# First layer of a two-layer image kernel: the next image's GroupNorm statistics taken by ScalarE as shifted sums, with the order of ScalarE's evacuations and the PSUM banks of the 1x1 convolution changed

## The chip, the cores and the metric

One core of a Trainium2 chip runs the whole program. The metric is the device time of one execution in microseconds (us). All data is float32.

## The reference, cut to what matters

The input is x of shape 8 x 192 x 128 x 128. Two layers follow one another; only the first is touched by the change.

```
# layer 0
x = x + attention(groupnorm(x))        # groupnorm: 32 groups of 6 channels, over 6*128*128 elements
  qkv  = 1x1 conv (192 -> 576), then depthwise 3x3 conv with zero padding
  attn = softmax over 48x48 per head of normalize(q) . normalize(k)^T * temperature   (4 heads)
  out  = 1x1 conv (192 -> 192) of attn . v
# layer 1
x = x + likelihood(groupnorm(x))       # four small per-channel layers with tanh, then sigmoids
```

The normalisation of an image needs mean and variance of each channel over all 16384 pixels before its first 1x1 convolution: the group's rstd scales the weights (`ws_a`, `ws_b`) and its mean gives a bias.

## The kernel before

**Tiling.** The 192 channels lie as 128 (`xa`, `sxa`, `yxa`: "a" part, 1024 columns a block) and 64 channels folded twice over the partitions (`xb`, `sxb`, `yxb`: "b" part, 512 columns a block). An image is 16 blocks of 8 rows (1024 pixels). The program text calls a block (j, s) with j from 0 to 7 and s 0 or 1; below, "slot (j,s)" is the stretch in which TensorE starts on that block. Everything is double buffered by s.

**One slot on TensorE (PE)**, in program order: `conv1x1` (five results k = 0 to 4 of 128 output channels each; k = 0 is the folded 64 channels of v, k = 1 to 4 are q, k and v tiles t = 0 to 3), `conv_tile4` (the depthwise taps of the folded tile), `proj` (attention output and projection for a block of the image before), `taps_of_3` (seven of nine depthwise taps of tile 3), and `tg`: transposes of the previous block's tiles 0 to 2 and the gram matmuls of q and k, in eight chunks. PSUM has 8 banks: conv1x1 uses two pairs, banks 0,1 and 2,3, in turn (`cs`); `taps_of_3` writes banks 0,1; `proj` writes banks 2,3 and 4 (`T4O`, shared with conv_tile4); the transposes use banks 5,6 and the gram matmuls bank 7.

**One slot on ScalarE (ACT)**, in program order: copy the two halo rows into `pbuf` and `p4` (L719, L720), evacuate the five results of conv1x1 with a bias (L733 for k = 0, L746 for the others), and after k = 1, 2, 3 start the depthwise accumulator with the centre tap (L752); evacuate conv_tile4 (L758); square the previous block for the norms (L666, each with an accumulated sum); evacuate taps_of_3 (`d3_evac_of`, L679 to L681); and evacuate the eight chunks of transposes (`evac_transposed`, L673). At some slots small steps are inserted: `norm_sqrt` and `attn_exp` of the attention in slot (0,1), `group_sqrt` of the GroupNorm in slots (7,0) and (7,1).

**One slot on VectorE (DVE)**: 24 depthwise taps (L1387, three tiles, eight taps each), the projection's residual add (L1357, L1360) with its statistics (L1337, L1340), two last taps of tile 3 (L1402), and between these two, `x_stats`: three `bn_stats` (L1337 twice, L1340 once) over a block of the **next** image, loaded apart into `sxa`, `sxb`. In slot (7,0) it takes two blocks, then `bn_aggr` over all sets gives `mv`, from which `group_means` on PE, `square_means` and `spread` on DVE and `group_sqrt` on ACT give the next image's scale.

**Queues.** SP issues all loads and stores in one order written out by hand (`turn`): load for the convolution, load for the statistics (waits until the block two before is taken, `st_done`), loads for the projection, then the stores of the previous block.

**Images.** Image 0 has no projection, image 1 has one from slot (1,0), images 2 to 6 are one loop body, image 7 has no next image. After image 7 a tail finishes the projections; then the second layer runs.

Of the kernel before, what the change touches and what calls it, by code (L numbers as in the profile page):

```python
# [71 lines left out]
def build(nc, x, wqkv, wdw, wproj, temp, grp, ident_in, diag_in, par, out):  # L72
# [6 lines left out]
    with ctx:  # L79
# [34 lines left out]
        sy_bs = [sb0("sy_bs_a", [CA, 2 * NBLK, 6]), sb0("sy_bs_b", [2 * CB, NBLK, 6])]  # L114
        mv = sb0("mv", [128, 2, 2])
# [73 lines left out]
        st_done = sem("st_done")  # L189
        c1_ready, evac_done = sem("c1_ready"), sem("evac_done")  # L190
# [451 lines left out]
        def _(act):  # L642
# [39 lines left out]

            def norm_sqrt(b):
                act.wait_ge(A["n2"], b + 1)
                nc.scalar.activation(nrm[:, 1, 0:ND], nrm[:, 0, 0:ND], ACT.Sqrt).then_inc(A["n"], 1)
# [8 lines left out]
            def image(b, y0, y1, has_next):  # L694
# [9 lines left out]
                for t in range(NT):  # L704
                    nc.scalar.activation(pbuf[:, 0, t, 1, 1:1 + W], ps[:, 2, t * W:t * W + W], ACT.Identity, bias=bias[:, t:t + 1])
                nc.scalar.activation(p4[64:128, 0, 0, 1:1 + W], ps[64:128, 3, 0:W], ACT.Identity,
                                     bias=bias[64:128, 4:5]).then_inc(evac_done, 1)

                def step(j, s, first=False, last=False, normed=None):
# [7 lines left out]
                    if not first:  # L717
                        act.wait_ge(evac_done, seq)
                        nc.scalar.activation(pbuf[:, s, :, 0:2, :], pbuf[:, 1 - s, :, RB:RB + 2, :], ACT.Copy)  # L719
                        nc.scalar.activation(p4[:, s, 0, :], p4[:, 1 - s, RB // 2, :], ACT.Copy)  # L720
                    if last:

                        nc.scalar.activation(pbuf[:, s, :, RB + 1, :], zt[:, :].rearrange("p (t w) -> p t w", w=PW), ACT.Copy)
                        nc.scalar.activation(p4[64:128, s, RB // 2, :], zt[64:128, 0:PW], ACT.Copy)
                    rows = RB - 1 if last else RB
                    for k in range(5):
                        cs = k % 2
                        src = c1set(cs).rearrange("p a (r w) -> p (a r) w", w=W)
                        act.wait_ge(c1_ready, seq + k + 1)
                        if k == 0:  # L730
# [12 lines left out]
                            parity(0, 0, 2, 2).then_inc(evac_done, 1)  # L743
                        else:
# [19 lines left out]
                d3_evac_of(b, 0, 0)  # L764
                if past:
                    evac_transposed(b - 1, HB - 1, 1)
                step(0, 1, normed=b - 1 if past else None)
                squares(b, 0, 0)
                d3_evac_of(b, 0, 1)
                if past:  # L770
                    attn_exp(b - 1)
                evac_transposed(b, 0, 0)

                def slots_of(j):
# [5 lines left out]
                    squares(b, j, 0)  # L780
                    d3_evac_of(b, j, 1)
                    evac_transposed(b, j, 0)
# [4 lines left out]
                squares(b, J - 1, 1)  # L787
                if y0:
                    group_sqrt(gy, gsy, b - 2)
                d3_evac_of(b, J, 0)  # L790
                evac_transposed(b, J - 1, 1)
# [6 lines left out]
                d3_evac_of(b, J, 1)  # L798
                if has_next:
                    bias_of(b + 1)  # L800
                evac_transposed(b, J, 0)

# [87 lines left out]
        def _(pe):  # L890
# [88 lines left out]
            def first_row(b):  # L979
                pe.wait_ge(row_loaded, b * 32 + 32)  # L980
                ge(pe, evac_done, b * 81)
                ge(pe, ya_done, b * NBLK - LAG)
                for t in range(5):
                    o = ps[:, 2, t * W:t * W + W] if t < NT else ps[:, 3, 0:W]
# [32 lines left out]
            def image(b, y0, y1, has_next):  # L1017
                past = not (isinstance(b, int) and b == 0)

                def conv1x1(j, s):  # L1020
# [3 lines left out]
                    for k in range(5):  # L1024
                        t = 4 if k == 0 else k - 1
                        cs = k % 2
# [740 lines left out]
```

## Time and profile before

| | |
|---|---|
| median of 3 runs | 9471.83 us (9463.51 to 9480.54) |
| the profiled execution: time, span | 9473.81 us, 9472.1 us |
| PE, DVE, ACT busy over the span | 94%, 95%, 71% |
| first layer | from the start to about 5190 us |
| images 0 to 7 begin their convolutions | from 92 us to about 4345 us |

"Busy" is time within an instruction; an entry in square brackets in a timeline is the idle time of the engine just before that row and who ended it. A row with "x6" is six instructions run together.

### The profile page before, as it was taken

The numbers are of one execution on the slowest core, as the hardware profiler recorded it, in microseconds if no ns is written. First come the engines' busy times: TensorE is split into PE (matmuls) and PEld (weight loads), VectorE is DVE, ScalarE is ACT, GpSimd is POOL, SyncE is SP. The second block draws the span as 40 slices with busy tenths as digits, with TensorE's granted clock in tenths as the row PEclk, the third lists the DMA queues.
The fourth block names the chain that finished last, engine by engine and source line by source line (L and its number), as shares of the span: only waits on it lengthen the run. The fifth ranks groups of instructions, "written<-read, shape, count | busy, mean of one in ns | idle before, by whom it ended". The sixth has DMA issues, their size and how long they took to land. (4 is left out here: it accounts for less than half of the span.)

```text
span 9472.1 us, 202545 instructions
## 1 busy us (share of the span) xinstructions
PE 8921.3 (94%) x67632; PEld 4159.2 (44%) x67632; DVE 8958.7 (95%) x8953; ACT 6707.3 (71%) x7392; POOL 2201.6 (23%) x3200
## 2 busy tenths in 40 slices
PE   6999999999999999999995599999999999999999
PEld 3444444444444444444442244444444444444444
DVE  7999999999999999999993899999999999999998
ACT  3655555555555455555550599999999999999998
POOL 0000000000000000000000255555555555555555
PEclk9999999999999999999997799999999999999999
DMA  3225556555555555554448355555555555555554
GB/s 102 70 77 150 167 153 174 171 153 169 154 166 164 156 171 161 166 169 144 140 139 309 75 127 125 128 125 127 125 127 125 127 126 126 126 126 126 126 126 107
DMA packets 686331, 1331.35 MB, mean 141 GB/s; under 512 B 125200, under 2 KB 420052, under 8 KB 685616
## 3 DMA queue, kind: packets, MB, share of 16 engines
q1 hardware_dynamic: 622320, 1220.61, 47.5%
q0 software_dynamic: 61632, 102.15, 3.9%
q8 instruction: 460, 7.54, 0.4%
q14 instruction: 127, 1.04, 0.0%
q10 hardware_dynamic: 1792, 0.01, 0.0%
HBM read 817.67 MB, written 504.57 MB: 140 GB/s over the span
## 5 line engine op out<-in xcount | busy, mean ns | idle before, releaser
L1387 DVE SCALAR_TENSOR_TENSOR acc<-pbuf,dwc,acc 128x1024 f32<-128x1024 f32 x3072 | 3708.0, 1281 | 164.1 <-ACT acc L752 164.0
L896 PE MATMUL ps<-t0b,w 64*64 64x456 f32 x10656 | 2228.8, 547 | 115.0 <-ACT t0b L828 110.1
L896 PE MATMUL ps<-zb,w 64*64 64x456 f32 x10656 | 2214.1, 542 | 3.5 <-issue 3.5
L896 PE MATMUL ps<-zb,w3h 64*64 64x456 f32 x10656 | 2216.6, 548 | 0.0
L896 PE MATMUL ps<-t2b,w3t 64*64 64x456 f32 x10656 | 2187.5, 542 | 0.0
L1646 DVE SCALAR_TENSOR_TENSOR zb<-xr,cur,ps 128x1368 f32<-128x1368 f32 x888 | 1451.7, 1635 | 39.5 <-PE ps L896 17.7
L1652 DVE SCALAR_TENSOR_TENSOR zb<-t1b,cur,zb 128x1368 f32<-128x1368 f32 x888 | 1454.4, 1638 | 0.0
L828 ACT ACTIVATE t0b<-xr,cur 128x1368 f32<-128x1368 f32 x888 | 1346.2, 1516 | 72.4 <-POOL w3t L582 72.4
L896 PEld LDWEIGHTS ps<-t0b,w 64*64 64x64 f32 x10656 | 809.0, 132 | 1300.6 <-issue 1293.4
L896 PEld LDWEIGHTS ps<-zb,w 64*64 64x64 f32 x10656 | 899.3, 133 | 1019.7 <-issue 1006.7
L844 ACT ACTIVATE t2b<-ps,cur 128x1368 f32<-128x1368 f32 x888 | 1244.2, 1401 | 53.0 <-PE ps L896 22.1
L836 ACT ACTIVATE t1b<-zb,cur 128x1368 f32<-128x1368 f32 x888 | 1266.1, 1426 | 6.0 <-DVE zb L1646 6.0
L553 POOL MEMSET w<- 128x128 f32 x1 | 0.2, 205 | 5192.1 <-DMA tab<-in_par_dram 5192.1
L896 PE MATMUL ps<-xa,ws_a 128*128 128x512 f32 (+1 forms) x3072 | 1090.7, 537 | 15.3 <-issue 13.3
L590 POOL TENSOR_TENSOR dif<-sig 128x456 f32<-128x456 f32 x444 | 514.1, 1158 | 1897.2 <-DVE zb L1652 1817.3
L896 PE MATMUL ps<-pbuf,taps 64*64 64x512 f32 x7168 | 886.4, 593 | 0.0
L746 ACT ACTIVATE pbuf<-ps,bias 128x1024 f32<-128x1024 f32 (+1 forms) x512 | 567.4, 1108 | 380.0 <-PE ps L896 380.0
L605 POOL DMA_DIRECT2D out_dram<-res x1480 | 822.0, 562 | 34.6 <-issue 34.6
L896 PE MATMUL ps<-qkt 128*96 128x96 f32 x4096 | 576.0, 264 | 224.9 <-ACT qkt L673 214.1
L896 PEld LDWEIGHTS ps<-t2b,w3t 64*64 64x64 f32 x10656 | 744.7, 133 | 18.1 <-issue 5.9
L896 PEld LDWEIGHTS ps<-xa,ws_a 128*128 128x128 f32 (+1 forms) x3072 | 432.3, 172 | 617.1 <-issue 589.7
L896 PE MATMUL ps<-p,band 128*128 128x512 f32 x1536 | 696.3, 602 | 0.0
(189 smaller groups left out, 10873.2 us busy)
## 6 DMA issues: line engine op xcount, KB each, us to landing
xr<-x_scratch SPq DMA_DIRECT2D x740, 342.0 KB, 4.9
x_scratch<-yxa SPq DMA_DIRECT2D x110, 1536.0 KB, 6.4
x_scratch<-yxb SPq DMA_DIRECT2D x220, 384.0 KB, 8.2
sxa<-in_x_dram SPq DMA_DIRECT2D x128, 512.0 KB, 6.4
v_scratch<-acc SPq DMA_DIRECT2D x128, 512.0 KB, 3.1
yxa<-in_x_dram SPq DMA_DIRECT2D x128, 512.0 KB, 7.2
va<-v_scratch SPq DMA_DIRECT2D x128, 512.0 KB, 8.1
xd<-x_scratch SPq DMA_DIRECT2D x740, 85.5 KB
```

The costliest lines, as they stand in the source:

```text
L553: nc.gpsimd.memset(w1[:, :, :], 0.0).then_inc(l1_zeroed, 1)
L590: nc.gpsimd.tensor_tensor(dif[:, :], sig[:, 0, :], sig[:, 1, :], ALU.subtract).then_inc(dif_done, 1)
L605: pool.dma_start(dst, res[64 * h + 3 * r:64 * h + 3 * (r + n), s, :]).then_inc(res_stored[s], 16)
L746: nc.scalar.activation(pbuf[:, s, t, 2:2 + rows, 1:1 + W], src[:, 0:rows, :], ACT.Identity, bias=bias[:, t:t + 1]).then_inc(evac_done, 1)
L828: nc.scalar.activation(t0b[:, side, :], xr[:, xs, :], ACT.Tanh, scale=cur[:, gp, K_S0:K_S0 + 1], bias=cur[:, gp, K_O0 + side:K_O0 + side + ...
L836: nc.scalar.activation(t1b[:, side, :], zb[:, side, par, :], ACT.Tanh, bias=cur[:, gp, K_C1 + side:K_C1 + side + 1]).then_inc(t1_done, 1)
L844: nc.scalar.activation(slots(t2b[:, side, :]), ps[:, PB:PB + 3, 0:SW], ACT.Tanh, bias=cur[:, gp, K_C2 + side:K_C2 + side + 1]).then_inc(t2 ...
L896: return nc.tensor.matmul(o, l, r, start=start, stop=stop, **kw)
L1387: nc.vector.scalar_tensor_tensor(out=a, in0=pbuf[:, s, t, dy:dy + RB, dx:dx + W], scalar=dwc[:, t, TAPS[n]:TAPS[n] + 1], in1=a, op0=ALU.mu ...
L1646: nc.vector.scalar_tensor_tensor(out=slots(zb[:, side, par, :]), in0=slots(xr[:, xs, :]), scalar=cur[:, gp, K_A1:K_A1 + 1], in1=ps[:, PA:P ...
L1652: nc.vector.scalar_tensor_tensor(out=zb[:, side, par, :], in0=t1b[:, side, :], scalar=cur[:, gp, K_F1:K_F1 + 1], in1=zb[:, side, par, :], ...
```

## The change

The statistics of the next image move from VectorE's `bn_stats` to ScalarE: `x_sums` runs over each tile twice, once as Identity and once as Square, both with a bias of minus a pivot (`npv`, the first pixel of each channel) and an accumulated sum. `x_moments` on VectorE turns the sums into `mv` in place of `bn_aggr`. In the slots `x_sums` stands after the evacuations of conv1x1 and before `norm_sqrt` and the evacuation of conv_tile4; for the last block it stands in slot (7,0) behind the squares. Image 0's own statistics stay on VectorE. Beside this the order in ScalarE's program is different: `evac_transposed` (and `attn_exp`) stand before `d3_evac_of`, and the halo copies behind the evacuation of k = 0. To go with it conv1x1 and `first_row` swap their bank pairs, and PE's waits move along: the wait for `d3_evac` is now at k = 1, the wait for the projection's add (`ya_done`) at k = 0.

```diff
+            def x_sums(b, j, s):
+                act.wait_ge(sx_loaded[s], (b * HB + j) * 48 + 48)
+                act.wait_ge(st_done, n16)
+                nc.scalar.activation(xj[:, :], sxa[:, s, :], ACT.Identity, bias=npv[:, 0:1],
+                                     accum_out=xs1[:, 0, at(blk, 1)]).then_inc(xj_done, 1)
+                act.wait_ge(xj_done, base + 1)
+                nc.scalar.activation(xj[:, :], sxa[:, s, :], ACT.Square, bias=npv[:, 0:1],
+                                     accum_out=xs2[:, 0, at(blk, 1)]).then_inc(xj_done, 1)
...                # the same pair on sxb, 512 columns, each behind a wait for the one before
@@ step on ScalarE
-                    if not first:
-                        act.wait_ge(evac_done, seq)
-                        nc.scalar.activation(pbuf[:, s, :, 0:2, :], ...)
-                        nc.scalar.activation(p4[:, s, 0, :], ...)
                     for k in range(5):
-                        cs = k % 2
+                        cs = 1 - k % 2
...
                             parity(0, 0, 2, 2).then_inc(evac_done, 1)
+                            if not first:
+                                act.wait_ge(evac_done, seq)
+                                (the two halo copies)
...
+                    if has_next and not last:
+                        if first:
+                            pivots(b + 1)
+                        x_sums(b + 1, j, s)
                     if normed is not None:
                         norm_sqrt(normed)
                     act.wait_ge(t4_done, n16 + 1)
@@ slots_of on ScalarE (slots (0,0), (0,1), (7,0) and (7,1) alike)
                     step(j, 0)
                     squares(b, j - 1, 1)
+                    evac_transposed(b, j - 1, 1)
                     d3_evac_of(b, j, 0)
-                    evac_transposed(b, j - 1, 1)
@@ slot (7,0)
                 squares(b, J - 1, 1)
+                if has_next:
+                    x_sums(b + 1, J, 1)
                 if y0:
                     group_sqrt(gy, gsy, b - 2)
@@ TensorE
-                ge(pe, ya_done, b * NBLK - LAG)
+                ge(pe, d3_evac, b * NBLK)              # first_row, now into banks 0,1
...
-                            ge(pe, d3_evac, n16)
+                            if y1:
+                                ge(pe, ya_done, n16 - LAG)
...
-                        if k == 1 and y1:
-                            ge(pe, ya_done, n16 - LAG)
+                        if k == 1:
+                            ge(pe, d3_evac, n16)
...
-                    pe.wait_ge(evac_done, b * 81 + j * 10 + (5 * s + 5))
+                    pe.wait_ge(evac_done, b * 81 + j * 10 + (5 * s + 6))   # proj
@@ VectorE
+            def x_moments(b):      # two tensor_reduce, two tensor_scalar, two tensor_tensor,
+                                   # two scalar_tensor_tensor, on 2 to 32 columns, behind three waits
-                    last_taps(b, j, s, (lambda: x_stats(b + 1, j, s)) if has_next else None)
+                    last_taps(b, j, s)
...
-                    x_aggregate(b + 1)
+                    x_moments(b + 1)
```

## Rows read from the trace of the kernel before

**Rows 1.** Windows, a stretch of images 1 and 2: busy per engine, PEclk, DMA share, GB/s
```profile
800.00:1450.00 650.00, 618.71 (x3284) 291.54 (x3282) 627.40 (x619) 341.64 (x504) 0.00 (x0) 0.99 0.58 165
```
**Rows 2.** Waits, 150 to 4650 us: total, times, longest
```profile
PE ps L896 <- ACT qkt L673: 196.7, 119, 2.8
```
**Rows 3.** Timeline of PE in middle slots of image 2: start, length
```profile
1739.17 0.87 PE L994 MATMUL ps<-ident,acc 128*128 128x128 f32 x6
1741.77 0.58 PE L896 MATMUL ps<-qkt 128*96 128x96 f32 x4 [1.73 <-ACT qkt L673]
1742.18 0.49 PE L994 MATMUL ps<-ident,acc 128*128 128x128 f32 x3
...
1743.25 0.58 PE L896 MATMUL ps<-qkt 128*96 128x96 f32 x4
...
1768.43 1.08 PE L896 MATMUL ps<-va,pt_a 128*64 128x512 f32 x4
```
**Rows 4.** Timeline of ACT, the same slot and the next
```profile
1739.40 0.60 ACT L679 ACTIVATE acc<-ps 128x512 f32<-128x512 f32 x1 [6.66 <-PE ps L896]
...
1765.76 0.60 ACT L758 ACTIVATE acc<-ps 128x512 f32<-128x512 f32 x1 [4.22 <-PE ps L896]
1766.26 1.05 ACT L666 ACTIVATE sqj<-acc 128x1024 f32<-128x1024 f32 x1
...
1767.52 1.06 ACT L666 ACTIVATE sqj<-acc 128x1024 f32<-128x1024 f32 x1
```
**Rows 5.** Timeline of DVE, the same slots
```profile
1722.68 15.63 DVE L1387 SCALAR_TENSOR_TENSOR acc<-pbuf,dwc,acc 128x1024 f32<-128x1024 f32 x13 [0.77 <-ACT acc L752]
...
1754.00 1.28 DVE L1337 BATCH_NORM_STATS2 sx_bs_a<-sxa 128x512 f32 x2
...
1755.79 1.27 DVE L1402 SCALAR_TENSOR_TENSOR acc<-pbuf,dwc,acc 128x1024 f32<-128x1024 f32 x1
...
1759.97 15.64 DVE L1387 SCALAR_TENSOR_TENSOR acc<-pbuf,dwc,acc 128x1024 f32<-128x1024 f32 x13 [0.52 <-ACT acc L752]
```
**Rows 6.** Timelines of ACT, DVE and PE in slot (0,1) of image 6
```profile
3783.75 0.19 ACT L685 ACTIVATE nrm<-nrm 128x3 f32<-128x3 f32 x1
...
3792.55 0.44 DVE L1430 TENSOR_SCALAR gtmp<-gram,inv_k 96x96 f32<-96x96 f32 x2
...
3793.93 0.51 PE L958 MATMUL ps<-ident,gtmp 96*48 96x96 f32 x4
...
3804.58 0.58 PE L896 MATMUL ps<-qkt 128*96 128x96 f32 x4 [2.82 <-ACT qkt L673]
...
3807.87 0.70 DVE L1450 TENSOR_SCALAR apad<-att,nrm 48x48 f32<-48x48 f32 x4
...
3810.22 3.71 PE L896 MATMUL ps<-wp,apad 48*128 48x192 f32 x24
```
**Rows 7.** Timelines of SP and ACT in slot (7,0), image 5; last, median landing
```profile
3667.62 1.13 SPq L300 DMA_DIRECT2D sxb<-in_x_dram x2
...
3668.36 1.28 ACT L647 ACT_TABLE_LOAD   x1
...
3677.91 0.87 ACT L673 ACTIVATE qkt<-ps 128x384 f32<-128x384 f32 x2
...
sxb<-in_x_dram SPq DMA_DIRECT2D x6, 128.0 KB, 6.0
```
**Rows 8.** Timeline of PE, last gram matmuls of image 5's slot (7,1)
```profile
3727.23 0.58 PE L896 MATMUL ps<-qkt 128*96 128x96 f32 x4 [0.21 <-ACT qkt L673]
```
**Rows 9.** Timeline of PE in image 0
```profile
113.48 5.42 PE L896 MATMUL ps<-p,band 128*128 128x512 f32 x12
...
127.09 1.08 PE L896 MATMUL ps<-xa,ws_a 128*64 128x256 f32 x8 [2.02 <-ACT acc L681]
...
607.18 0.59 PE L896 MATMUL ps<-mv,grp_a 128*128 128x1 f32 x2 [4.90 <-DVE mv L1293]
...
608.91 8.40 PE L896 MATMUL ps<-p,band 128*128 128x512 f32 x12
```

More of the change, by code:

```diff
@@ L114, in build @@
         sy_bs = [sb0("sy_bs_a", [CA, 2 * NBLK, 6]), sb0("sy_bs_b", [2 * CB, NBLK, 6])]
+        xj = sb0("xj", [128, BLK])
+        npv = sb0("npv", [128, 2])
+        xs1, xs2 = sb0("xs1", [128, 2, NBLK]), sb0("xs2", [128, 2, NBLK])
+        xr1, xr2, xdm, xdq = (sb0(n, [128, 2]) for n in ("xr1", "xr2", "xdm", "xdq"))
         mv = sb0("mv", [128, 2, 2])
@@ L681, in d3_evac_of, with pivots @@
                 nc.scalar.activation(acc[64:128, s, 3, HALF:BLK], ps[0:64, 1, :], ACT.Copy).then_inc(d3_evac, 1)
+            def pivots(b):
+                act.wait_ge(sx_loaded[0], b * HB * 48 + 48)
+                nc.scalar.activation(npv[:, 0:1], sxa[:, 0, 0:1], ACT.Copy, scale=-1.0)
+                nc.scalar.activation(npv[:, 1:2], sxb[:, 0, 0:1], ACT.Copy, scale=-1.0).then_inc(npv_ready, 1)
+                act.wait_ge(npv_ready, b)
+            def x_sums(b, j, s):
+                n16 = b * NBLK + j * 2 + s
+                blk = 2 * j + s
+                blk = blk if isinstance(blk, int) else act.snap(blk)
+                base = (n16 - NBLK) * 3
+                act.wait_ge(sx_loaded[s], (b * HB + j) * 48 + 48)
[5 more added lines that the diff above has]
+                                     accum_out=xs2[:, 0, at(blk, 1)]).then_inc(xj_done, 1)
+                act.wait_ge(xj_done, base + 2)
+                nc.scalar.activation(xj[:, 0:HALF], sxb[:, s, :], ACT.Identity, bias=npv[:, 1:2],
+                                     accum_out=xs1[:, 1, at(blk, 1)]).then_inc(xj_done, 1)
+                act.wait_ge(xj_done, base + 3)
+                nc.scalar.activation(xj[:, 0:HALF], sxb[:, s, :], ACT.Square, bias=npv[:, 1:2],
+                                     accum_out=xs2[:, 1, at(blk, 1)]).then_inc(st_done, 1)
             def norm_sqrt(b):
@@ L772, in image @@
                 evac_transposed(b, 0, 0)
+                d3_evac_of(b, 0, 1)
                 def slots_of(j):
@@ L797, in image @@
                     group_sqrt(gx, gs, b + 1)
-                d3_evac_of(b, J, 1)
                 if has_next:
@@ L801, in image @@
                 evac_transposed(b, J, 0)
+                d3_evac_of(b, J, 1)
             images(act, image)
@@ L1056, in conv1x1 @@
                                     rows = xb[r, s, :].rearrange("p (r e w) -> p r e w", e=2, w=W)[:, :, e, :]
-                                    last = mm(ps[64 * e:64 * e + 64, h, 0:q], ws_b[r, 512 + 64 * e:576 + 64 * e], rows, start=False)
+                                    last = mm(ps[64 * e:64 * e + 64, 2 * cs + h, 0:q], ws_b[r, 512 + 64 * e:576 + 64 * e], rows, start=False)
                         elif k % 2:
@@ L1310, in x_aggregate @@
                 aggregate(gx, sx_bs, mv, gs)
+            def x_moments(b):
+                chain = b * 3 - 3
+                sizes = (NPX, NPX // 2)
+                dve.wait_ge(st_done, b * NBLK + NBLK)
+                nc.vector.memset(gs[:, 0, 0:1], 0.0).then_inc(gx["mv_marked"], 1)
+                nc.vector.tensor_reduce(xr1[:, :], xs1[:, :, :], AX.X, ALU.add)
+                nc.vector.tensor_reduce(xr2[:, :], xs2[:, :, :], AX.X, ALU.add).then_inc(xs_chain, 1)
+                dve.wait_ge(xs_chain, chain + 1)
+                for t, size in enumerate(sizes):
+                    last = nc.vector.tensor_scalar(xdm[:, t:t + 1], xr1[:, t:t + 1], 1.0 / size, None, ALU.mult)
+                last.then_inc(xs_chain, 1)
+                dve.wait_ge(xs_chain, chain + 2)
+                nc.vector.tensor_tensor(mv[:, :, 0], xdm[:, :], npv[:, :], ALU.subtract)
+                nc.vector.tensor_tensor(xdq[:, :], xdm[:, :], xdm[:, :], ALU.mult).then_inc(xs_chain, 1)
+                dve.wait_ge(xs_chain, chain + 3)
+                for t, size in enumerate(sizes):
+                    last = nc.vector.scalar_tensor_tensor(out=mv[:, t, 1:2], in0=xr2[:, t:t + 1], scalar=1.0 / size, in1=xdq[:, t:t + 1],
+                                                          op0=ALU.mult, op1=ALU.subtract)
+                last.then_inc(gx["mv_ready"], 1)
             def x_scale(b):
@@ L1389, in conv_taps, with last_taps @@
                                                        op0=ALU.mult, op1=ALU.add).then_inc(dw_chain, 1)
-            def last_taps(b, j, s, between=None):
+            def last_taps(b, j, s):
                 n16 = b * NBLK + j * 2 + s
@@ L1398, in last_taps @@
                     if tap > PE_TAPS:
-                        if between is not None:
-                            between()
                         dve.wait_ge(v3_done, n16 * (9 - PE_TAPS) + (tap - PE_TAPS))
@@ L1475, in image @@
                 conv_taps(b, 0, 0, 5, 8)
-                last_taps(b, 0, 0, (lambda: x_stats(b + 1, 0, 0)) if has_next else None)
+                last_taps(b, 0, 0)
                 if past:
@@ L1497, in image @@
                 conv_taps(b, 0, 1, 6, 8)
-                last_taps(b, 0, 1, (lambda: x_stats(b + 1, 0, 1)) if has_next else None)
+                last_taps(b, 0, 1)
                 middle(dve, b, slots_of)
```

33 lines of the change are left out of this document (15 added, 18 removed).

## The prediction

> **What bounds the kernel now.** I read the page first, then the windows by stage, the waits, and the timelines engine by engine. The window over images 1 and 2 shows two engines near full: of 650 us VectorE is busy 627.4 and TensorE 618.7, ScalarE only 341.6 [rows 1]. Shares this close don't say which one sets the pace, so the timelines of one slot are needed. There the reader sees a period of 1759.97 - 1722.68 = 37.29 us, in which VectorE stands still for 0.52 to 0.77 us, and each time it is ScalarE's L752 that ends it, i.e. a result of this slot's 1x1 convolution that isn't there yet [rows 5]. VectorE therefore waits for TensorE. TensorE itself waits once a slot: it has transposed the first two chunks (from 1739.17) and idles 1.73 us until L673 has copied the first of them [rows 3]. The list of waits has this 119 times, 196.7 us in all, the largest wait of TensorE in the layer [rows 2]. ScalarE is not short of time: it idled 6.66 us before, but when `taps_of_3` ends it first does the three copies of `d3_evac_of`, 3 x 0.60 us, and only then L673 [rows 4]. So TensorE's loop, with this stall in it, is the bound in the middle slots, and VectorE runs 0.73 us a slot below it (0.52 of waiting and some 0.2 between instructions).
>
> **The change part by part.**
>
> *Order of the copies.* With `evac_transposed` in front, TensorE's start of the gram matmuls lies behind the transposes as it does in the later chunks: 1743.25 - 1742.18 = 1.07 us, where it is now 1741.77 - 1739.17 = 2.60 [rows 3]. That is 1.53 us a slot. The three copies of `d3_evac_of` now run after the last L673, beside the last gram matmuls and the convolution's k = 0, which goes into banks 2,3 and doesn't need them; k = 1 does. Their 1.8 us [rows 4] stand against 0.4 us of gram and the two microseconds of k = 0 (eight of its sixteen matmuls take 1.08 [rows 9]), so I cost them at nothing; without the cover they would give back up to 1.8. VectorE's `last_taps` wait for them too, but come far later in the slot. The halo copies go into ScalarE's gap after k = 0. The waits moved to k = 0 (`ya_done`) and to `proj` (one evacuation more) are met long before, since the add is done before the gram matmuls are, and conv_tile4 stands ahead of `proj`.
>
> *VectorE's statistics.* They take 1755.79 - 1754.00 = 1.79 us a block [rows 5], for 112 blocks 200 us. None of it shortens the loop directly, as TensorE is the bound; it keeps VectorE out of the way. VectorE's own period goes to 37.29 - 0.52 - 1.79 = 35.0 us, TensorE's to 37.29 - 1.53 = 35.8, so VectorE keeps 0.8 us of slack and the full 1.53 is gained. Had only the order been changed, VectorE at 36.8 would have capped the gain at about 0.5.
>
> *ScalarE's sums.* No row shows Identity or Square with a bias tile and an accumulated sum. The nearest is L666, also 1024 columns from SBUF with its sum read out: 1767.52 - 1766.26 = 1.26 us start to start [rows 4]. For 512 columns the low end is L758's 0.50 plus a read of about 0.2, the high end the wide price, 1.26. Four of them cost 3.9 to 5.0; I take 2 x 1.26 + 2 x 0.8 = 4.1, as the length falls with the columns. They stand where ScalarE now idles 4.22 us before L758 [rows 4]: hidden. If they are longer, the evacuation of conv_tile4 is late, which the second half of `proj` (at 1768.43 [rows 3]) waits for; it now ends at 1766.36, so another 2.1 us are free. The Trainium skill's page "ScalarE: Activation LUTs", section "What ACT_TABLE_LOAD costs", gives 280 ns plus 0.833 ns a column for an ACTIVATE whose bias is a pointer; by it the four would be an estimated 3.7 us before the reads of their sums, some 4.4 with them. That is within the same cover, and the sum would not move.
>
> *`x_moments` for `bn_aggr`.* Eight tiny instructions behind three waits in place of two; equal within half a microsecond, and ahead of need. Nothing.
>
> *Slot (0,1), images 1 to 6.* Here `norm_sqrt` stands behind the sums, and VectorE waits for it; now it runs at 3783.75 [rows 6]. All that follows on VectorE moves by 4.1: L1430 ends at 3797.1 instead of 3792.99, and TensorE's transposes of the attention, now at 3793.93, start 3.2 us late. The gram stall of this slot is 2.82, as the exp and its table load stand in it too; without both it is 0.2 (1.73 - 1.53), so TensorE is only 0.6 behind. Then `attn_proj` waits for L1450, which ends at 3808.57 + 4.1 = 3812.7 where TensorE now starts at 3810.22 [rows 6]. Result: +2.5 us, in place of a gain.
>
> *Slot (7,0), images 1 to 6.* The sums of block 15 wait for its load, issued until 3668.75 with 6.0 us to land: 3674.75. Four sums to 3678.85, then the table load (1.28) and the square root, which now lie ahead of the wait: 3680.3 for the first L673, now 3677.91 [rows 7]. That is +2.4 us. The page named above adds a drain of about 1.38 us to each table load; by it this term would be 3.8 and the total 7 us worse. VectorE's `y_scale` is held up by the same delay, within its slack of that slot.
>
> *Image ends.* `first_row` waits for all `d3_evac`. The last L673 ends at about 3727.2 [rows 8]; 1.8 us of copies against 0.4 of gram: +1.4 us, seven times. The stall of slot (7,1) was not there, so nothing is gained in it.
>
> *Image 0.* It has no projection; its VectorE period is the longer one now, and the lag ends in a wait of TensorE for `mv` of 4.90 us, after which conv_tile4 takes 8.40 instead of 5.42 [rows 9]. After: 14 x 1.53 = 21.4, the 2.02 of slot (0,0) [rows 9], the 4.9 and the 3.0 vanish; back go 2.0 for the late sums of slot (7,0) and 1.4 at the end: -27.9.
>
> **The sum.** Images 2 to 6: 13 slots x 1.53 = 19.9, less 2.5, 2.4 and 1.4, is 13.6 each: 68. Image 1: nearly the same, 13.5 (no y root in slot (7,0), a longer wait in (0,1)). Image 7 has no sums: 14 x 1.53 = 21.4 and 1.6 in slot (0,1): 23.0; in its slot (7,1) VectorE's last taps set the end. Image 0: 27.9. Together 132 us. The span of the profiled execution goes from 9472.1 to 9340, its time from 9473.8 to 9341; the median of the runs, 9471.8, is 2 us lower than that time, so 9340. The second layer isn't touched.
>
> **Rivals.**
> 1. *The clock drops in the new stalls.* In slot (7,0) TensorE would idle 1.73 + 2.4 = 4.1 us. After the 4.90 of image 0 the same twelve matmuls took 8.40 instead of 5.42, half the rate for a while; after 2.82 in slot (0,1) the following ones didn't [rows 6, 9]. 4.1 lies between. Price 3.0 x 6 = 18 us: 9358. The Trainium skill's "TensorE: Matmul & The Clock Gate", Part 1, has the clock fall from 2.4 to 1.2 GHz when the engine has been idle; by it I would count this in.
> 2. *The two special slots cost nothing* (the load lands early, the root isn't missed): 6 x (2.5 + 1.5 + 2.4 + 1.5) = 47 us more gain, 9293. For it: VectorE gets ahead by its freed 1.79. Against it: it is gated by ScalarE's L752 in both.
> 3. *A new wait takes part of the 1.53*: `d3_evac` at k = 1 or the halo copies, each of which has under 1 us to spare. With 0.7 of 1.53 gone in 110 slots: 77 us back, 9417.
> 4. *Slower: the sums are dear.* Beyond 4.22 + 2.1 = 6.3 us for the four, every microsecond falls on TensorE in `proj` of each slot; at 7.8 it eats the 1.53, at 9 it costs 1.2 us in each of 84 slots and some 5 more in both special slots of six images, against 50 gained in images 0 and 7: 9472 + 101 + 60 - 50, about 9580. It needs twice the price of L666; only the waits of each for the one before speak for it.
> 5. *No change*: the stall only moves to another wait of the same length, 9470. For it: ScalarE does the same work after the same event. Against it: TensorE has other work in that time.
>
> **How the numbers follow.** My forecast 0.52 (own range 9315 to 9370), rival 1 0.16, rival 2 0.1, rival 3 0.12, rival 4 0.05, rival 5 0.05. The range 9295 to 9415 leaves out rivals 4 and 5 and the ends of 2 and 3. What a measurement can tell from no change is about 0.2%, 19 us: faster 0.9, same 0.05, slower 0.05.
>
> **What would show it.** TensorE's wait for L673 gone from 119 times 1.65 to near 0.2 each; period in middle slots 35.8 us; VectorE's waits for L752 longer; L758 right behind the sums, of 4.1 us; waits of TensorE for L1430 and L1450 of 3.2 and about 2 in slot (0,1), for L673 of 4.1 in slot (7,0). The prediction is wrong if a wait for `d3_evac` appears at the convolution, or if VectorE shows no idle time.

## The result

The changed kernel takes 9393.9 us (median of 4 runs, 9382.4 to 9396.1) where the kernel before takes 9469.7 (4 runs, 9463.5 to 9480.5) on the same chip: a ratio of 0.9916, 95% interval 0.9901 to 0.9931, faster by 76 us. The forecast was 9340, 54 us lower. The profiled execution of after has a span of 9380.7 us against 9472.1. A second set of runs, beside some of the experiments, gave 9387.9 (4 runs, 9379.8 to 9394.0; span 9392.3), ratio 0.9906, interval 0.9891 to 0.9921.

> The changed kernel once more, on the same chip as the three others of this call, so that they can be compared with it directly. Both theories: 9394 within 10 us; its interval against the kernel before narrower than that of the first measurement.

### The profile page after: what moved, and what is told of

It reads as the page before. It is cut to its first block and busy times, and to the rows that moved or that the text cites. A ratio compares the mean times of both kernels' runs of the same rounds, so it can differ in the third digit from the quotient of the medians.

```text
span 9380.7 us, 203440 instructions
## 1 busy us (share of the span) xinstructions
PE 8960.5 (96%) x67632; PEld 4149.0 (44%) x67632; DVE 8768.4 (93%) x8659; ACT 7134.0 (76%) x8302; POOL 2206.2 (24%) x3200
## 3 DMA queue, kind: packets, MB, share of 16 engines
q14 instruction: 137, 1.12, 0.0%
## 5 line engine op out<-in xcount | busy, mean ns | idle before, releaser
L678 ACT ACTIVATE qkt<-ps 128x384 f32<-128x384 f32 x1024 | 489.9, 491 | 962.2 <-PE ps L1032 961.1
L558 POOL MEMSET w<- 128x128 f32 x1 | 0.2, 205 | 5112.6 <-DMA tab<-in_par_dram 5112.6
```

The costliest lines, as they stand in the source:

```text
L558: nc.gpsimd.memset(w1[:, :, :], 0.0).then_inc(l1_zeroed, 1)
L678: nc.scalar.activation(qkt[:, c % 2, :], ps[:, TR + c % 2, 0:384], ACT.Copy).then_inc(tr_evac, 1)
```

## The profile after, beside the one before

**Where the first layer ends.** The pages list a memset of GpSimd that waits for the second layer's table; its start is a mark between the layers that every kernel here has. Columns: busy time and mean ns, then idle time and its releaser. Before and after:

```profile
L553 POOL MEMSET w<- 128x128 f32 x1 | 0.2, 205 | 5192.1 <-DMA tab<-in_par_dram 5192.1
```

```profile
L558 POOL MEMSET w<- 128x128 f32 x1 | 0.2, 205 | 5112.6 <-DMA tab<-in_par_dram 5112.6
```

The first layer is 79.5 us shorter (71.2 in the second set, 5120.9). The second layer, whose code is the same, is the span less this mark: 4280.0 before, 4268.1 after. Kernels whose second layer is untouched and undisturbed show 4267.5 to 4280.0 here, without a pattern that I can name; these 12 us are not the change's.

**Middle slots: the stall is gone.** Timeline of TensorE and of VectorE in the changed kernel, slots of image 2:

```profile
1701.29 0.87 PE L1032 MATMUL ps<-ident,acc 128*128 128x128 f32 x6
1702.50 0.58 PE L934 MATMUL ps<-qkt 128*96 128x96 f32 x4 [0.33 <-ACT qkt L678]
...
1738.39 0.58 PE L934 MATMUL ps<-qkt 128*96 128x96 f32 x4 [0.33 <-ACT qkt L678]
```

```profile
1468.40 15.63 DVE L1447 SCALAR_TENSOR_TENSOR acc<-pbuf,dwc,acc 128x1024 f32<-128x1024 f32 x13 [1.13 <-ACT acc L784]
...
1504.29 15.63 DVE L1447 SCALAR_TENSOR_TENSOR acc<-pbuf,dwc,acc 128x1024 f32<-128x1024 f32 x13 [0.77 <-ACT acc L784]
...
1540.54 2.48 DVE L1447 SCALAR_TENSOR_TENSOR acc<-pbuf,dwc,acc 128x1024 f32<-128x1024 f32 x2 [1.13 <-ACT acc L784]
```

In the list of waits (150 to 4650 us; total, times, longest) the entry of [rows 2] is now

```profile
PE ps L934 <- ACT qkt L678: 64.1, 121, 5.2
```

TensorE goes from its transposes to the gram matmuls in 1702.50 - 1701.29 = 1.21 us, where it took 2.60 [rows 3], and waits 0.33 instead of 1.73. The period is 35.89, and 36.25 in every second slot, where the loop over block pairs jumps back. Before, the two were 37.29 and 37.57, so the gain is (74.86 - 72.14) / 2 = 1.36 us a slot. VectorE still waits for the 1x1 convolution's result, now 0.77 and 1.13 instead of 0.52 and 0.77 [rows 5]: TensorE sets the pace.

**The sums are hidden.** Timeline of ScalarE, the same image:

```profile
1722.17 1.14 ACT L703 ACTIVATE xj<-sxa,npv 128x1024 f32<-128x1024 f32 x1
1723.21 0.19 ACT L703 ACTIVATION_READ_ACCUMULATOR xj<-sxa,npv  x1
...
1725.80 0.72 ACT L712 ACTIVATE xj<-sxb,npv 128x512 f32<-128x512 f32 x1
...
1726.52 0.58 ACT L794 ACTIVATE acc<-ps 128x512 f32<-128x512 f32 x1
```

Start to start the four take 1726.52 - 1722.17 = 4.35 us, and the evacuation of conv_tile4 behind them is in time. The 1.14 us of 1024 columns and the 0.72 us of 512 are what the Trainium skill's "ScalarE: Activation LUTs", section "What ACT_TABLE_LOAD costs", gives for a bias by pointer, an estimated 1.13 and 0.71.

**Four waits at three places give part of the gain back.** Slot (7,0), timelines of ScalarE and TensorE:

```profile
1773.26 1.15 ACT L703 ACTIVATE xj<-sxa,npv 128x1024 f32<-128x1024 f32 x1 [5.87 <-DMA sxb<-in_x_dram]
...
1777.49 1.28 ACT L652 ACT_TABLE_LOAD   x1
1778.78 0.20 ACT L652 ACTIVATE gsy<-gsy 128x2 f32<-128x2 f32 x1
...
1779.41 0.96 PE L934 MATMUL ps<-qkt 128*96 128x96 f32 x4 [3.65 <-ACT qkt L678]
...
1780.81 0.85 PE L934 MATMUL ps<-qkt 128*96 128x96 f32 x4
```

The end of image 2, TensorE:

```profile
1831.04 0.49 PE L934 MATMUL ps<-xra,ws_a 128*128 128x128 f32 x2 [1.12 <-ACT acc L686]
...
1832.97 0.79 PE L934 MATMUL ps<-xra,ws_a 128*128 128x128 f32 x2
...
1837.31 1.97 PE L934 MATMUL ps<-xa,ws_a 128*64 128x256 f32 x8
```

Slot (0,1) of image 3, VectorE and TensorE:

```profile
1894.01 0.17 DVE L1475 TENSOR_SCALAR nrm<-nrm 128x3 f32<-128x3 f32 x1 [4.50 <-ACT nrm L717]
...
1895.24 1.21 PE L934 MATMUL ps<-nrm,shift 128*96 128x1 f32 x16 [1.27 <-DVE nrm L1480]
1896.38 2.99 PE L934 MATMUL ps<-va,pt_a 128*128 128x512 f32 x4
...
1918.75 4.83 PE L934 MATMUL ps<-wp,apad 48*128 48x192 f32 x24 [1.73 <-DVE apad L1508]
1923.51 1.97 PE L934 MATMUL ps<-xa,ws_a 128*64 128x256 f32 x8
1925.41 2.90 PE L934 MATMUL ps<-xb,ws_b 64*64 64x256 f32 x12
```

The reader is to see two things at each: a wait that was foreseen in kind, and behind it matmuls that take longer than the same ones elsewhere. The gram group of four takes 0.85 instead of 0.50; a pair of the first row 0.79 instead of 0.49; the eight of 256 columns 1.97 instead of the 1.08 of [rows 9]; `attn_proj` 4.83 instead of 3.71 [rows 6]. TensorE runs at the lower of its two levels, 1.2 instead of 2.4 GHz; below this is called the half rate. Windows over two of these stretches in the changed kernel show it directly (the granted clock is the third number from the end, 1.00 is full speed):

```profile
1777.80:1784.50 6.70, 5.08 (x28) 5.09 (x29) 5.38 (x9) 3.41 (x7) 0.00 (x0) 0.50 0.00 0
1832.30:1842.50 10.20, 10.20 (x36) 5.23 (x36) 2.28 (x2) 3.43 (x9) 0.00 (x0) 0.50 0.52 176
```

Over the first slots of image 3, before and then after:

```profile
1867.30:1980.00 112.70, 107.44 (x529) 49.63 (x531) 98.50 (x116) 57.19 (x84) 0.00 (x0) 0.97 0.51 146
```

```profile
1831.00:1945.00 114.00, 110.04 (x505) 51.25 (x506) 90.07 (x105) 66.21 (x105) 0.00 (x0) 0.91 0.47 137
```

Before isn't free of it either. In slot (7,1), behind the one-column matmuls of the bias, its granted clock is 0.51 from 1857.4 to 1864.3 us, and in slot (0,1) of image 3 it falls during `attn_proj`:

```profile
1952.90:1959.70 6.80, 6.80 (x25) 2.41 (x24) 5.76 (x7) 1.37 (x2) 0.00 (x0) 0.51 0.00 0
```

**What each place costs.** The start of `conv_tile4` marks every slot on TensorE. The marks of after around the end of image 2, in slots (7,0), (7,1), (0,0), (0,1) and (1,0):

```profile
1757.87 1.53 PE L934 MATMUL ps<-p,band 128*128 128x512 f32 x3
...
1801.18 2.39 PE L934 MATMUL ps<-p,band 128*128 128x512 f32 x5
...
1852.66 1.55 PE L934 MATMUL ps<-p,band 128*128 128x512 f32 x3
...
1888.56 1.99 PE L934 MATMUL ps<-p,band 128*128 128x512 f32 x4
...
1938.48 1.99 PE L934 MATMUL ps<-p,band 128*128 128x512 f32 x4
```

The marks of before are 1798.46, 1837.54, 1884.92, 1922.21 and 1969.53. The distances, and those of the experiments below:

| kernel | (7,0) to (7,1) | (7,1) to (0,0) | (0,0) to (0,1) | (0,1) to (1,0) |
|---|---|---|---|---|
| before | 39.08 | 47.38 | 37.29 | 47.32 |
| after | 43.31 | 51.48 | 35.90 | 49.92 |
| order only | 47.58 | 50.54 | 35.89 | 46.38 |
| sums only | 42.77 | 47.77 | 37.30 | 50.61 |
| root first | 43.48 | 51.55 | 35.90 | 44.16 |
| early load | 38.07 | 51.29 | 35.89 | 49.90 |
| end order | 43.27 | 46.51 | 35.89 | 51.53 |
| all three | 38.00 | 48.17 | 35.90 | 45.82 |
| all three, two matmuls | 41.19 | 46.05 | 35.89 | 42.55 |

(The same place varies from image to image: in the last row slot (7,0) waited 2.35 us for a load that landed later, 0.65 in the row above.) So the three special distances cost 4.23, 4.10 and 2.60 us, 10.9 together, where the prediction had 2.4, 1.4 and 2.5. As means over the ends of images 2 to 6 they are 4.1 and 3.8, and over slot (0,1) of these images 3.9. The two halves tell where two of them come from: the loss behind (7,1) comes with the new order (50.54 against 47.77), the one behind (0,1) with the sums (50.61 against 46.38).

## The experiments

In each, "first layer" is the mark of GpSimd in the profiled execution; it is 5112.6 and 5120.9 in the two of the changed kernel, mean 5116.8.

**The two halves by themselves.** One kernel has the new order and banks with VectorE's statistics kept, the other the sums with the old order:

```
 order only (against after)
-                    if has_next and not last:
...
-                        x_sums(b + 1, j, s)
...
-                    last_taps(b, j, s)
+                    last_taps(b, j, s, (lambda: x_stats(b + 1, j, s)) if has_next else None)
```

> The changed order of ScalarE's copies and the swapped bank pairs alone; the next image's statistics stay bn_stats on VectorE. Theory (TensorE sets the pace before, VectorE has 0.52 us of waiting a slot): the stall of TensorE at the first gram matmul goes, but VectorE, which needs 36.77 us a slot, becomes the bound: middle slots 36.8 us instead of 37.29, TensorE idle somewhere else for about 1 us a slot, total about 0.5 x 84 + 1.5 x 14 (image 7) = 60 us less at most, about 9410 to 9430. Rival (the order alone brings everything, VectorE's statistics didn't matter): 35.8 us a slot, total as the full change or better, 9340 to 9390. Rival (the order brings nothing by itself): 37.3 a slot, 9470.

```
 sums only (against after)
-                    evac_transposed(b, j - 1, 1)
                     d3_evac_of(b, j, 0)
+                    evac_transposed(b, j - 1, 1)
...
```

(with the banks and the waits of before)

> The sums on ScalarE alone, in the old order of copies and with the old bank pairs. Theory: TensorE's stall of 1.73 us a slot stays, so the middle slots stay at 37.3 us; VectorE idles about 2.3 us a slot instead of 0.5; image 0, whose pace VectorE sets, gains some 8 us by its end; in slots (0,1) and (7,0) of images 1 to 6 TensorE loses some 3 to 8 us each: total 9480 to 9530, slower than before. Rival (VectorE was the bound): 35.5 to 36 us a slot, 9300 to 9350.

Order only: 9433.8 us (5 runs), ratio 0.9958, interval 0.9944 to 0.9972, 39 us faster. VectorE has no idle time left from one slot to the next, and in slot (7,0) TensorE waits for it:

```profile
1713.87 18.03 DVE L1441 SCALAR_TENSOR_TENSOR acc<-pbuf,dwc,acc 128x1024 f32<-128x1024 f32 x15
...
1750.56 2.48 DVE L1441 SCALAR_TENSOR_TENSOR acc<-pbuf,dwc,acc 128x1024 f32<-128x1024 f32 x2
```

```profile
1795.09 0.59 PE L928 MATMUL ps<-gsy,grp_a 128*128 128x1 f32 x2 [6.11 <-DVE gsy L1335]
```

VectorE's period is 36.69 us, as foreseen (36.8). But it doesn't cap TensorE's slots, as the prediction had it: by the marks of conv_tile4 they take 35.89 and 36.25 in the middle of images 2 to 6, as in the changed kernel. VectorE falls behind by some 0.6 us a slot, and TensorE pays for it in slot (7,0), which takes 47.58. By the starts of the images' first rows, images 2 to 6 take 615.6 us each, against 614.1 after and 619.7 before. Image 0, where TensorE also waits 13.56 us for `mv`, takes 546.7, against 517.7 after (520.6 in the second set) and 544.5 before. So the order alone brings most of what the change brings in images 2 to 6, and of the 35 us that the sums add to it (first layer 5147.8 to 5112.6) 29 lie in image 0, in the second set 26 of 27.

Sums only: 9515.1 (5 runs), ratio 1.0044, interval 1.003 to 1.0058, 42 us slower. The stall of TensorE stays:

```profile
1712.60 0.58 PE L934 MATMUL ps<-qkt 128*96 128x96 f32 x4 [1.65 <-ACT qkt L678]
...
1750.23 0.58 PE L934 MATMUL ps<-qkt 128*96 128x96 f32 x4 [1.73 <-ACT qkt L678]
```

With the old order the freed VectorE brings 6.6 us in image 0 (537.9) and nothing in the middle slots of the others, where TensorE waits; and the special places cost 3.7 + 0.4 + 3.3 us at the end of image 2 (table), so images 2 to 6 take 9.7 us more each. The halves add up to about 0, together they give 76, and 88 in the second set. Each does more with the other there: the sums take 26 to 29 us from image 0 with the new order and 6.6 with the old.

**Root ahead of the sums.** In `step`, `norm_sqrt` is put before the sums:

```
+                    if normed is not None:
+                        norm_sqrt(normed)
                     if has_next and not last:
...
                         x_sums(b + 1, j, s)
-                    if normed is not None:
-                        norm_sqrt(normed)
```

> The changed kernel with the square root of the attention's norms (norm_sqrt) ahead of the sums in slot (0,1). Theory (the missing gain is stalls in the special slots and half-rate stretches of TensorE's clock that follow them): the waits of TensorE in slot (0,1), 1.27 us for the norms and 1.73 us for the attention, vanish, and with them the half-rate stretches behind them (projection 2.99 + 1.77 instead of 1.88 + 1.13, attention projection 4.83 instead of 3.71, first results of the next convolution 1.97 + 2.90 instead of 1.08 + 1.72): 3.0 + 5.1 = 8 us in each of six images, total 9393.9 - 48 = 9346. Rival (only the stalls count, the clock falls anyway): 3 x 6 = 18 us, 9376. Rival (these stalls are off the path): 9394.

9365.4 us (4 runs), ratio 0.9886, interval 0.9871 to 0.9901; first layer 5085.5, 31 less than after. The wait of VectorE and of TensorE for the root is gone and the projection runs at full rate, but the second wait of the slot, shorter now, is still followed by half the rate:

```profile
1886.92 1.98 PE L934 MATMUL ps<-va,pt_a 128*128 128x512 f32 x4
...
1906.70 3.87 PE L934 MATMUL ps<-wp,apad 48*128 48x192 f32 x24 [0.92 <-DVE apad L1508]
1910.50 1.97 PE L934 MATMUL ps<-xa,ws_a 128*64 128x256 f32 x8
```

The gain lies between the two expectations: of the 8 us of the larger theory this image shows 49.92 - 44.16 = 5.8, three others some 4.1 (45.8), and the 0.92 us wait keeps the rest.

**The last load earlier.** SP issues the load of block 15's statistics ahead of the convolution's load of the same slot, not behind it and the row's:

```
+                    if has_next and end:
+                        stats_load(b + 1, na, nb, j, s)
                     conv_load(b, ra, rb, j, s, RB - 1 if end else RB)
                     if has_next:
                         if end:
                             row_load(b + 1, na, nb)
-                        stats_load(b + 1, na, nb, j, s)
+                        else:
+                            stats_load(b + 1, na, nb, j, s)
```

> The changed kernel with the load of the statistics' last block issued at the head of SP's turn for slot (7,1), ahead of the convolution's load and the first row's, some 6 us earlier. Theory: the sums of that block no longer wait for their load (5.87 us in the changed kernel), the square root follows before taps_of_3 ends, and TensorE's wait of 3.65 us in slot (7,0) and the half-rate stretch behind it (gram matmuls 0.85 to 0.96 instead of 0.50 to 0.58, about 2.2 us) vanish: 5.5 us in each of images 2 to 6, some 3 in images 0 and 1, minus nothing: 9394 - 31 = 9363. Rival (stall alone): 9394 - 18 = 9376. Rival (the load is late because of the traffic, not its place): 9394.

9355.1 us (4 runs), ratio 0.9872, interval 0.9856 to 0.9887; first layer 5086.0. In the list of waits ScalarE's wait for the load falls, here after and then this kernel (total, times, longest), and TensorE waits 0.72 us in slot (7,0) instead of 3.65:

```profile
ACT xj L703 <- DMA sxb<-in_x_dram: 40.1, 6, 7.8
```

```profile
ACT xj L706 <- DMA sxb<-in_x_dram: 17.7, 6, 3.7
```

The distance is 38.07, 5.2 us less than after and 1.0 less than before: the loss at this place was the late load, and the half rate behind it went with it. The gain is that of the larger theory (9363) and some 8 us more.

**The end of the image.** The copies of `d3_evac` for the last block, on which `first_row` waits, go ahead of the last `evac_transposed`:

```
+                d3_evac_of(b, J, 1)
...
                 evac_transposed(b, J, 0)
-                d3_evac_of(b, J, 1)
```

> The changed kernel with the evacuation of tile 3 put back ahead of the transposes' in slot (7,1) alone, where the bias sums cover it, so that the next image's first row waits for nothing. Theory: the wait of 1.12 us ahead of the first row goes, seven times, and with it the half-rate stretch over the first row and the first result of the next convolution (first row 6.3 instead of 4.2 us, k = 0 5.0 instead of 2.7): 1.1 + 4.4 = 5.5 us x 7 = 38, total 9356. Rival (the half rate there comes from the bias sums and the slow transposes before, as in the kernel before): 1.1 x 7 = 8 us, 9386.

9354.9 us (4 runs), ratio 0.9876, interval 0.9861 to 0.9891; first layer 5078.8, 38 less. The first row waits for nothing and is at full rate:

```profile
1816.62 0.41 PE L934 MATMUL ps<-xra,ws_a 128*128 128x128 f32 x2
...
1821.66 1.08 PE L934 MATMUL ps<-xa,ws_a 128*64 128x256 f32 x8 [0.87 <-issue]
```

A wait of 1.12 us had cost 5.0 us of this distance: the wait itself and some 4.5 us of matmuls at the half rate, less the 0.87 us for which TensorE now stands still behind the first row.

**All three.**

> The changed kernel with all three edits: norm_sqrt ahead of the sums in slot (0,1), the early load of the last block, and tile 3's evacuation ahead of the transposes' in slot (7,1). Theory (the three places lose independently, each its stall and its half-rate stretch): 28.5 (measured for the first) + 39 (measured for the last) + 31 = 98 us below 9394, 9295, which is below the 9340 of the prediction, as that had counted the stalls as part of the change. Rival (a later wait takes back what the earlier places give): 9320 to 9350.

9296.8 us (5 runs), ratio 0.9815, interval 0.9801 to 0.9828; first layer 5024.1, 93 us less than after, against 31 + 31 + 38 = 100 of the three alone. They nearly add.

**Matmuls without use in the waits.** If the wait's effect on the clock is what costs, TensorE can be kept busy in it:

```
+            def keep_warm(n, bank):
+                for _ in range(n):
+                    mm(ps[:, bank, 0:256], ident[:, :], grp_a[:, 0:256])
...
+                    keep_warm(3, TR)        # ahead of norm_select
...
+                    keep_warm(3, TR)        # ahead of attn_proj
...
+                    pe.wait_ge(tr_evac, b * 128 + 128 - 8)
+                    keep_warm(2, TR)        # ahead of first_row
```

> The changed kernel with every stall left in, but TensorE kept at work in three of them by matmuls of constants whose result nobody reads: three of 256 columns ahead of the norms' selection and three ahead of the attention's projection in slot (0,1), two ahead of the next image's first row. Theory (what is lost beyond the stalls is the clock, which falls behind an idle stretch): the waits of 1.27, 1.73 and 1.12 us are filled, the half-rate stretches behind them (1.9, 3.2 and 4.4 us) vanish, and the dummies add at most 0.3 us each where longer than the wait: 6 x 5.1 + 7 x 4.4 - 6 = 55 us, 9394 - 55 = 9339. Rival (the clock isn't the cause; the long durations are contention or operands' reads): no gain, and the dummies cost 0 to 10 us: 9394 to 9404.

9399.8 us (5 runs), ratio 0.9925, interval 0.9912 to 0.9939: no gain over after in total, as the rival had it. But in the profile two effects cancel. The granted clock of the execution rises from 0.976 (second set of after) to 0.983 and the first layer ends at 5082.4, 34 us earlier; the second layer takes 4315.6 instead of some 4270. There TensorE's list of waits, empty or of one entry in the others, shows (5600 to 9200 us)

```profile
PE ps L934 <- issue: 39.0, 31, 1.5
```

and the timeline shows one such wait at each jump back of the loop over group pairs, 112.7 us after the one before or a multiple of it:

```profile
6263.35 0.60 PE L934 MATMUL ps<-t0b,w 64*64 64x456 f32 x2 [1.11 <-issue]
```

The instruction queue of the page carried 498 packets instead of 460. That the first layer gained 34 and not some 50 has its cause in slot (0,1): with the projection back at full rate TensorE waits 1.72 us for `gtmp`, on the chain of VectorE that starts at the late root. And the half rate after `first_row` stayed (1.78 us for the eight of 256 columns), as did that of slot (7,0), where nothing was put in.

**What lengthened the second layer.** Three kernels; the first and the second put empty instructions on TensorE between the layers (100 behind after, 156 behind the last kernel), the third replaces each matmul without use by four empty instructions.

```
+            for _ in range(100):
+                pe.nop(nofuse=True)
```

> The changed kernel with 100 empty instructions on TensorE behind the last matmul of the first layer, ahead of the second layer's loop, at a place where TensorE waits for VectorE anyway. Nothing else is changed; the code of the second layer only lies some 100 instructions further on, about as far as the matmuls without use had moved it. Theory (the 46 us that the kernel with those matmuls lost in its second layer come from where the loop's code lies: TensorE stood still for 1.0 to 1.45 us after each jump back): the first layer as in the changed kernel, the second 46 us longer, some 9434. Rival (they come from something the matmuls do, such as the clock or the memory): no change, 9388, with no waits of TensorE at the jump.

> The kernel with the matmuls without use, and 156 empty instructions on TensorE ahead of the second layer's loop, so that with the some 100 of the matmuls the loop's code is moved by about 256 instructions in all. Theory (it is the place of the loop's code that counts, and it counts from block to block of the size of one packet of the instruction queue, 16 KB): the waits at the jump are gone, the second layer is back at 4270, and the gain of the first layer shows: 5082 + 4270, some 9354. If the place counts in another step: 9400 as before, and the waits stay. Rival (the matmuls themselves do it): 9400.

> The kernel with the matmuls without use, with each of them replaced by four empty instructions (a 256-column matmul is two weight loads and two passes), at the same places of the first layer. The code of TensorE so has the length it had there, but nothing is computed by it. What gave 34 us in the first layer and what cost 46 in the second are told apart. Theory (the matmuls' columns keep the clock up in the first layer; the length of the code is what costs in the second, since moving only the second layer's code, by 100 or by 256 instructions in all, changed nothing): first layer as in the changed kernel, 5117, second 4316 with about 31 waits of TensorE at the jump, 9433. Rival A (the matmuls do both): 9388, no waits at the jump. Rival B (the added instructions alone, not the columns, helped the first layer): 5082 there, 9354 or 9400.

Medians (4 runs each) 9389.2, 9401.2 and 9392.3; ratios 0.9909 (0.9893 to 0.9926), 0.9924 (0.9907 to 0.9941) and 0.991 (0.9893 to 0.9926). Second layer 4273.6, 4328.8 and 4270.6; 31 waits at the jump only in the second, which has the matmuls. My theory of the place of the loop's code predicted otherwise for all three. It falls in the form in which I put it, but isn't excluded altogether: the trace shows no empty instruction, so whether they took room in TensorE's code can't be seen, and the instruction queue had 460, 499 and 460 packets. What stays shown: with these matmuls at three places of the first layer the second waits 31 times at the jump, and the queue carries 38 or 39 packets more; without them neither is there, nor with two such matmuls at one place (the last kernel below: 460 packets). Why is open. The third kernel, with the added wait but without the matmuls, has its first layer at 5119.5, within the 5112.6 to 5120.9 of the changed kernel: the 34 us came from the matmuls' work.

**All three, and two matmuls ahead of `attn_proj` alone** (and 230 empty instructions between the layers):

```
+                    pe.wait_ge(tr_evac, b * 128 + 8)
+                    keep_warm(2, TR)
                     attn_proj(b - 1)
```

> The kernel with all three mendings (root ahead of the sums, last statistics load ahead, copies of the first row ahead), and two matmuls without use in the wait ahead of attn_proj, 1.0 us in a wait that lasts until 1.0 us after the gram matmuls; with 230 empty instructions ahead of the second layer's loop, so that its code is moved by about 256. In the kernel with the three mendings attn_proj took 4.84 us instead of 3.71 and the twenty matmuls behind it 4.86 instead of 2.80. Theory (the half rate there lies on the path): 3.2 us less in each of 6 images, 19 us: 9278. Rival (VectorE's lead takes it up, as it took up part of the gain of the earlier matmuls without use): 9297. Either is 46 us more if the place of the loop's code is bad.

9276.5 us (4 runs), ratio 0.9795, interval 0.9779 to 0.9811, the fastest version here. First the kernel with all three, then this one:

```profile
1882.24 4.84 PE L937 MATMUL ps<-wp,apad 48*128 48x192 f32 x24 [0.91 <-DVE apad L1511]
1887.01 1.97 PE L937 MATMUL ps<-xa,ws_a 128*64 128x256 f32 x8
1888.91 2.89 PE L937 MATMUL ps<-xb,ws_b 64*64 64x256 f32 x12
```

```profile
1876.26 1.06 PE L937 MATMUL ps<-grp_a,ident 128*128 128x256 f32 x4
1877.25 3.71 PE L937 MATMUL ps<-wp,apad 48*128 48x192 f32 x24
1880.89 1.08 PE L937 MATMUL ps<-xa,ws_a 128*64 128x256 f32 x8
1881.90 1.72 PE L937 MATMUL ps<-xb,ws_b 64*64 64x256 f32 x12
```

The matmuls fill the wait, and everything behind them takes its full-rate time. First layer 5004.7, 19.4 us less than 5024.1 (expected 19); the second is 4267.5, with no waits at the jump. Here, with the wait no longer than the work put in it, the half rate alone is isolated: 3.3 us of the distance (45.82 to 42.55).

## Why the forecast was 54 us too low

The direction, the mechanism of the middle slots and the places of the losses were right; the losses were sized too small, and what the order would do alone was wrong. By the steps, with the starts of the images' first rows on TensorE (before 91.3, 635.7, 1247.0, 4345.4 for images 0, 1, 2 and 7; after 91.7, 609.4, 1217.1, 4287.7):

- **The sum**: -132 predicted for the first layer, -79.5 measured in the profiled execution, 52.5 short. In the second set's execution the first layer is 71.2 shorter.
- **Image 0**: -27.9 predicted, 544.5 to 517.7, -26.7 measured. **Image 7 and the rest of the layer**: -23.0 predicted, -21.8. Both look right, in part by luck of the mark: a first row starts ahead of the half rate behind an image's end, which so counts for the next image. By the marks of conv_tile4 image 0 gains 21.5 us (539.3 to 517.8), 6 less than predicted, and image 7 with the rest 24.8 (829.7 to 804.9), 2 more. In the second set image 0 takes 520.6 between first rows.
- **Images 2 to 6**: -13.6 each predicted, (3098.4 - 3070.6) / 5 = -5.6 measured. **Image 1**: -13.5 predicted, 611.3 to 607.7, -3.6 measured. This is the failed part: 5 x 8.0 + 9.9, 50 of the 52.5 us. The second set shows the same, 614.3 and 607.7 an image.
- **1.53 us a slot**: 1.36 measured. TensorE keeps a wait of 0.33 for the first copy, where I had its gram start 1.07 behind the transposes, as in the later chunks; and the slot at the jump gains 1.31. Thirteen slots: 2.2 us an image.
- **Sums 4.1 us, hidden in the idle 4.22**: 4.35, hidden. **`d3_evac` at nothing**: right, no wait for it at the convolution. **VectorE below TensorE**: right in the changed kernel. With the order alone the gain was to be capped at about 0.5 us a slot by VectorE; TensorE's middle slots ran at 35.89 and 36.25 there all the same, and VectorE's debt fell due in slot (7,0).
- **Slot (7,0), +2.4**: 4.23. The wait for the load was foreseen (3.65 us of TensorE, 4.1 expected). Missed: the gram matmuls behind it at half the rate. The first rival had this, with a chance of 0.16, at 3.0 us in this place only.
- **Image end, +1.4**: 4.10, the term that was most wrong. The wait is as foreseen (1.12), but the first row and the five microseconds behind it run at half the rate.
- **Slot (0,1), +2.5**: 2.60 in image 3, by other terms than the prediction's. The wait of 3.2 us for L1430 isn't there (one wait for `gtmp` of 6.7 in the whole layer); TensorE waits 1.27 us for the norms ahead of it instead, which the prediction left out, and the projection behind runs partly at the half rate (2.99 us for the four instead of the 1.98 with the root first). `attn_proj` starts behind its wait and is for a part at half the rate, but before had half the rate there too in this image: its L896 takes 4.10 instead of 3.71, then 1.98 and 3.14. I had read the slot in image 6 alone, where it runs full [rows 6]. Before shows it in images 2, 3 and 5 of seven, after in all. In images 4 and 6, where before takes 44.14 for this distance, the cost is 5.8: more by just what before lost there in image 3, 0.4 + 0.9 + 1.4 + 0.5 = 3.2 us, or 1.3 on the mean of five images.

Together 2.2 + 1.8 + 2.7 + 0.1 + 1.3 = 8.1 us an image, the missing 8.0. (These are the sizes in images 2 and 3; with the means of five images it is 7.7, against 7.8 by the marks of conv_tile4.) So the step that failed is the price of the special places: I counted each as its wait, and took it from one row at 2.82 us and one at 4.90 us that only the longer would bring the clock down. The runs show it after waits of 0.9 to 1.3 us, and before itself shows it in slot (0,1) of images 2, 3 and 5.

The second layer, costed at nothing, was 12 us shorter in this execution, within what it varies by here, and not foreseen. So the span's miss is 41 us (9380.7 against 9340) and the first layer's 52.5.

## What to carry to other kernels

A change that shortens the repeated slot can make the rare ones, where something is first waited for, more expensive: cost each of them for the wait and for the matmuls behind it at half the rate, and read such a place in every image, not in one. Put what another engine waits for ahead of added work on the same engine (the root, the last copies, the last load): here three such moves of a line or two gave 93 us in the first layer, more than the change they mended (79.5). An engine that needs longer than the bound in each slot doesn't slow the slots at once: where buffers let it fall behind, its debt falls due at the next place that waits for it (6.11 us in slot (7,0) with the order alone). Split the time at a mark between stages before believing a null result: the kernel with the idle matmuls was level in total, 34 us faster in one layer and 46 slower in the other.

## What the runs showed of the hardware

- The length of a wait alone doesn't tell whether TensorE's granted clock falls. It fell after waits of 0.91, 0.92 and 1.12 us behind gram matmuls of 96 columns, and after one of 1.27 us that stood behind twelve matmuls of 512 columns and ahead of sixteen of one column. It fell after only 0.46 us behind the one-column matmuls of the bias (0.51 from 1857.4 to 1864.3 us of before), and in image 3 of before 8.7 us after the last wait had ended, with transposes, gram matmuls and `attn_proj` between (0.51 from 1952.90). The wait of 1.65 to 1.73 us in each middle slot of before, with only 0.9 us of transposes between it and a long run of 512-column matmuls, brought no slower row (1.00 from 1500 to 1860 us). The Trainium skill's "TensorE: Matmul & The Clock Gate", Part 1, has the clock fall with idleness; these rows show that waits far shorter than the 4.90 of [rows 9] do it too.
- The square root stands at 1778.78 where its table load began at 1777.49 and took 1.28: nothing visible lies between them, and the load itself began 0.02 us behind the last of the sums' reads (1777.28, 0.19 long). The drain of 1.38 us in the Trainium skill's "ScalarE: Activation LUTs", "What ACT_TABLE_LOAD costs", isn't seen here.
- Matmuls in one loop can be followed by waits at the jump of another, far behind it: 31 waits, 39.0 us, with 38 more packets on the instruction queue. The cause is open.
